# Attention scores in two passes instead of three: the high and low parts of q side by side on the partitions

## The chip, the cores and the metric

One core of a Trainium2 chip runs the whole kernel. The metric is device time in microseconds (us), the median of the runs shown; lower is better.

## The reference, cut to what matters

Input x has 4 batches of 1024 tokens with 256 features (4096 tokens in all); a context of 77 tokens per batch gives keys and values. The reference is a layer with cross attention and then a mixture of experts:

```
x = x + attention(layernorm(x), ctx, ctx, mask)      # 16 heads of 16
x = x + ffn(layernorm(x))                            # 8 experts, top 2, and a shared gated MLP
```

In the attention, `scores = q·k / 4` per head (16 products summed), a softmax over the 77 keys, then `p·v` and an output projection. Only the scores' matrix products change here.

## The kernel before, in words

**Precision.** Products that need more than one fast pass of TensorE split each fp32 operand into a high part (rounded to TensorE's fp32r type) and a low part (the rest), and add three passes: high·high, high·low, low·high (`PASSES`, L59; `product`, L1461).

**Stages.** The work of the first stage (to about 284 us) goes in steps `s` from -1 to 7, one for each group of 512 tokens (four tiles of 128 rows). Step `s` runs the attention of group `s` (`att`), the end of the attention and the routing of group `s-1` (`ffn`: output projection, second layernorm, gate, ranks), and the layernorm and q projection of group `s+1` (`front`). Step -1 has only the front, step 0 has no `ffn`, step 7 no `front`. Behind it come the shared MLP and the routed experts, which this change does not touch.

**Scores.** q is kept transposed in `qT`: for each half `c` of the 16 heads, 128 partitions hold 8 heads of 16 features, once the high part and once the low part. The keys stand in `kbd` as block-diagonal matrices: for each batch, half and part, 128 rows by 8 x 77 = 616 columns, where head h's columns are zero outside head h's 16 rows. DVE (VectorE) builds those of batch 0 (L1052), POOL (GpSimd) those of the others in step 0 (L650). For each tile, `scores` (L1500) fills three PSUM banks `SB` (6, 6 and 4 heads wide, so the second one takes its columns from both halves) with three passes each: 12 matmuls, six of 308 columns, three of 462, three of 154.

**The order on each engine** is written out by hand, one list for each engine, with semaphores between them:

- PE (TensorE), `step` L1594: scores of tile 0; transposes of the last group's attention (`attn_T`); scores 1; output projection (`out_proj`); transposes of the probabilities of tile 0 (`probs_T`, three parts); scores 2; P·V of tile 0 (`probs_V`); tile 1 likewise; transposes for the gate (`xn2_T`); scores 3; tile 2's `probs_T`; `gate_logits`; transposes of the next group's normalised x; `probs_V` of tile 2; first two parts of `probs_T` of tile 3; first half of the q projection (`q_half(0)`); `ranks`; third part of `probs_T` of tile 3; `q_half(1)`; `probs_V` of tile 3.
- ACT (ScalarE), L836: exponentials (`exp_tile`), copies of the transposed probabilities from PSUM (`probT_tile`), the high parts of everything that is split, layernorm's scaling. At the end of a step: `probT_tile(s, 3)`, then the two halves of q's high part (L890).
- DVE, L1203: softmax's maxima and subtractions (`softmax`, seven instructions a tile's banks), the low parts (`low`), layernorm statistics, the routing's small operations (`route_top`, `route_weights`, `route_pos`). At the end of a step: the two halves of q's low part (L1265), then `norm` of tile 3.

Three waits matter below. The transposed probabilities alternate between two PSUM banks, so the third part of a tile's `probs_T` needs the first part copied out, and `ranks`, which writes in one of these banks, waits for the same copy:

```python
if ffn:
    pt_ev.wait(pe, s, 3 * 3 + 2 - 2)     # L1652
    ranks(g, RKB)
```

`scores(s, 0)` waits for both halves of q's low part (L1502), and `norm` of tile 3 stands behind them on DVE (L1265, L1269). `q_half(0)` waits for both low halves of the transposed x (`xnT_lo`, L1646).

Of the kernel before, what the change touches and what calls it, by code (L numbers as in the profile page):

```python
# [14 lines left out]
P = 128  # L15
B, S, D = 4, 1024, 256
SK = 77
# [60 lines left out]
C_END = C_TAILID + 2 * E  # L78
# [16 lines left out]
def xattn_ffn_kernel(nc, x, ctxT, mask, mask_rows, wq, wk, wv, wo, bq, bk, bv, bo, gate, w13, w2, b13, b2,  # L95
# [7 lines left out]
    with ExitStack() as ctx:  # L103
# [43 lines left out]
        kval = sb1("kval", [P, DC, B, SK])  # L147
        kfill = sb1("kfill", [P, DC, B, SK])
# [129 lines left out]
        rowhead = cst[:, C_ROWH:C_ROWH + HH]  # L278
        headmask = cst[:, C_HEADM:C_HEADM + NCH * CH_HEADS]
# [301 lines left out]
        def _(pool):  # L581
# [46 lines left out]
            def keys_filled():  # L628
                pool.wait_ge(s_ksum, 1)
                made(nc.gpsimd.tensor_tensor(kmean[:, :, 1:B], ksum[:, :, 1:B],  # L630
                                             rcnt[:, 1:B].unsqueeze(1).broadcast_to([P, DC, n]), ALU.mult))
                made(nc.gpsimd.tensor_tensor(fill, inval[:, 1:B, :].unsqueeze(1).broadcast_to([P, DC, n, SK]),
                                             kmean[:, :, 1:B].unsqueeze(3).broadcast_to([P, DC, n, SK]), ALU.mult))
                made(nc.gpsimd.tensor_tensor(full, val, fill, ALU.add))
                made(nc.gpsimd.tensor_copy(hi, full))
                made(nc.gpsimd.tensor_tensor(lo, full, f32(hi), ALU.subtract))

# [110 lines left out]
        def _(act):  # L748
# [87 lines left out]
            def step(s, ffn, att, front):  # L836
# [146 lines left out]
        def _(dve):  # L983
# [63 lines left out]

            def other_sums():
                dve.wait_ge(s_kval, 1)
                nc.vector.reduce_sum(ksum[:, :, 1:B], kval[:, :, 1:B, :], axis=AX).then_inc(s_ksum, 1)  # L1050

            def key_blocks(c):  # L1052
                if c == 0:
                    dve.wait_ge(s_cst, 16)
                for hl, k in ((HI, khi), (LO, klo)):
                    last = nc.vector.tensor_tensor(
                        kbd[:, 0, hl, c, :].rearrange("p (h k) -> p h k", k=SK),
                        f32(k[:, c, 0, :]).unsqueeze(1).broadcast_to([P, HH, SK]),
                        rowhead.unsqueeze(2).broadcast_to([P, HH, SK]), ALU.mult)
# [76 lines left out]
            def route_top(g):  # L1136
# [5 lines left out]
                for t in range(TT):  # L1142
# [4 lines left out]
                                        ALU.subtract).then_inc(d_ok.sem, 1)  # L1147
                for t in range(TT):
                    last = nc.vector.max_index(topi[:, t, :], top[:, t, :], logits[:, t, :])
# [53 lines left out]
            def step(s, ffn, att, front):  # L1203
# [20 lines left out]
                if s == -1:  # L1224
                    first_keys()
                    weight_low(wq_sb, wq_raw, 1)
                elif front:
                    ln1(s + 1)
# [17 lines left out]
                if s == -1:  # L1246
                    key_blocks(0)
                    first_values()
# [88 lines left out]
            route_top(NG - 1)  # L1337
            route_weights(NG - 1)
# [115 lines left out]
        def _(pe):  # L1454
# [45 lines left out]
            def scores(s, t):  # L1500
                if t == 0:
                    q_lo.wait(pe, s)  # L1502
# [10 lines left out]
                n0, n1 = 6 * SK, HH * SK  # L1513
# [80 lines left out]
            def step(s, ffn, att, front):  # L1594
# [41 lines left out]
                if att:  # L1636
                    probs_V(s, 2)
                    probs_T(s, 3, (0, 1))
# [11 lines left out]
                if att:  # L1650
                    if ffn:
# [223 lines left out]
```

## Time and profile before

| | us |
|---|---|
| median of 3 runs (lowest, highest) | 623.62 (621.92, 624.73) |
| the profiled execution's own time | 624.39 |
| its span, first to last instruction | 622.6 |
| first matmul of the scores, in step 0 | 25.73 |
| first matmul of the scores, in step 7 | 255.66 |
| first matmul of the shared MLP, behind step 7 | 285.06 |

A row of the timeline gives the start from the beginning of the span, the duration, the engine, the line, the operation, the tile written and those read, the shape, and how many equal instructions were merged; in brackets stands how long the engine had been idle before it and what it waited for. PEld rows are TensorE's weight loads, which run beside its matmuls. The granted TensorE clock is full (1.00) in every step of the attention.

### The profile page before, as it was taken

The numbers are of one execution on the slowest core, as the hardware profiler recorded it, in microseconds if no ns is written. First come the engines' busy times: TensorE is split into PE (matmuls) and PEld (weight loads), VectorE is DVE, ScalarE is ACT, GpSimd is POOL, SyncE is SP. The second block draws the span as 40 slices with busy tenths as digits, with TensorE's granted clock in tenths as the row PEclk, the third lists the DMA queues.
The fourth block names the chain that finished last, engine by engine and source line by source line (L and its number), as shares of the span: only waits on it lengthen the run. The fifth ranks groups of instructions, "written<-read, shape, count | busy, mean of one in ns | idle before, by whom it ended". The sixth has DMA issues, their size and how long they took to land.

```text
span 622.6 us, 13463 instructions
## 1 busy us (share of the span) xinstructions
PE 595.0 (96%) x4000; PEld 528.9 (85%) x4000; DVE 483.5 (78%) x1172; ACT 312.2 (50%) x637; POOL 243.0 (39%) x354
## 2 busy tenths in 40 slices
PE   5899999999999999999999999999999999999997
PEld 3898898989989989898887888888888788878886
DVE  4796879797888878886587768888888788857665
ACT  3344557667575858576675434343344334422322
POOL 3449303526170707262627414444444444430000
PEclk9799999999999999999999999999999999999999
DMA  6301232525257525058559573333323333338993
GB/s 208 102 2 34 69 103 68 171 68 172 67 197 281 170 105 177 27 183 298 214 177 348 197 237 103 105 98 109 105 95 97 110 104 103 95 120 271 368 354 112
DMA packets 58859, 93.78 MB, mean 151 GB/s; under 512 B 5832, under 2 KB 48072, under 8 KB 56488
## 3 DMA queue, kind: packets, MB, share of 16 engines
q1 hardware_dynamic: 49648, 70.45, 34.3%
q0 software_dynamic: 7136, 19.96, 9.2%
q10 hardware_dynamic: 2008, 2.52, 1.2%
q8 instruction: 35, 0.57, 0.4%
q14 instruction: 32, 0.26, 0.1%
HBM read 54.09 MB, written 38.83 MB: 149 GB/s over the span
## 4 chain that ended last, share of the span: by engine, by line
PE 58%; DMA 14%; DVE 12%; issue 7%; ACT 7%; POOL 1%; SPq 1%; DVEq 0%; ACTq 0%; POOLq 0%
PE ps L1465 37%; DMA ys_scratch<-ye,yidx 10%; PE ps L1545 9%; PE ps L1534 5%; ACT xn L773 3%; PE ps L1458 3%; DMA xs<-xs_scratch 2%; DVE prob L1098 2%; PE ps L1588 2%; DVE attnT L1010 2%; DVE gf L1306 2%; PE ps L1751 1%; ACT we_sb L834 1%; PE ps L1494 1%; ACT probT L766 1%
## 5 line engine op out<-in xcount | busy, mean ns | idle before, releaser
L737 POOL DMA_INDIRECT ys_scratch<-ye,yidx x71 | 69.6, 981 | 111.1 <-DMA ys_scratch<-ye,yidx 80.3
L1465 PE MATMUL ps<-we_sb,xsT 128*128 x426 | 110.4, 394 | 0.7 <-issue 0.7
L1465 PE MATMUL ps<-x2t_sb,sw_sb 128*128 128x512 f32 (+1 forms) x384 | 93.0, 392 | 0.0
L1465 PEld LDWEIGHTS ps<-we_sb,xsT 128*128 128x128 f32 x426 | 75.2, 188 | 13.2 <-issue 0.8
L1465 PEld LDWEIGHTS ps<-x2t_sb,sw_sb 128*128 128x128 f32 x384 | 70.2, 188 | 13.4
L948 ACT ACTIVATE hT<-ps 128x256 fp32r<-128x256 f32 x71 | 27.3, 384 | 106.8 <-PE ps L1774 106.8
L675 POOL DMA_INDIRECT xs_scratch<-scaled,posi x64 | 67.2, 1050 | 26.3 <-issue 17.1
L1545 PE MATMUL ps<-vblk,probT 128*128 128x102 f32 x640 | 76.1, 274 | 0.0
L1545 PEld LDWEIGHTS ps<-vblk,probT 128*128 128x128 f32 x640 | 74.6, 192 | 0.7
L766 ACT ACTIVATE probT<-ps 128x512 f32<-128x512 f32 (+1 forms) x96 | 46.7, 522 | 46.6 <-PE ps L1534 46.3
L1384 DVE TENSOR_TENSOR hb<-ps,b_sb 128x512 f32<-128x512 f32 x71 | 49.1, 692 | 25.7 <-PE ps L1465 25.5
L1465 PE MATMUL ps<-we_sb,hT 128*128 x426 | 68.3, 296 | 0.3 <-DVE hT L1390 0.3
L1465 PE MATMUL ps<-kbd,qT 128*128 128x308 f32 (+2 forms) x384 | 68.0, 323 | 0.6
L1465 PEld LDWEIGHTS ps<-kbd,qT 128*128 128x128 f32 x384 | 55.9, 190 | 6.9 <-DVE prob L1098 5.0
L643 POOL TENSOR_SCALAR ve<-mv 128x4 f32<-128x4 f32 x16 | 3.6, 225 | 140.2 <-DVE mv L999 139.6
L1465 PEld LDWEIGHTS ps<-we_sb,hT 128*128 128x128 f32 x426 | 55.3, 189 | 0.6 <-issue 0.5
L1091 DVE TENSOR_REDUCE mx<-ps 128x6 f32<-128x462 f32 (+1 forms) x96 | 53.4, 576 | 2.8 <-PE ps L1465 1.6
L1465 PEld LDWEIGHTS ps<-sw_sb,gs 128*128 128x128 f32 x384 | 48.9, 190 | 6.9 <-DVE gs L1311 5.0
L1465 PE MATMUL ps<-sw_sb,gs 128*128 128x256 f32 x384 | 52.0, 285 | 2.6 <-DVE gs L1311 2.0
L1098 DVE TENSOR_TENSOR prob<-ps,mx 128x462 f32<-128x462 f32 (+1 forms) x96 | 52.4, 573 | 0.0
L1534 PE MATMUL ps<-cst,prob 128*128 128x128 f32 x320 | 46.5, 276 | 2.3 <-ACT probT L766 2.3
L758 ACT ACTIVATE prob<-prob 128x1232 f32<-128x1232 f32 x32 | 39.3, 1227 | 13.6 <-DVE prob L1098 12.7
(169 smaller groups left out, 1026.6 us busy)
## 6 DMA issues: line engine op xcount, KB each, us to landing
xs<-xs_scratch SPq DMA_DIRECT2D x71, 130.0 KB, 2.0
x2t_scratch<-x2T SPq DMA_DIRECT2D x8, 1024.0 KB, 4.4
x2t_sb<-x2t_scratch SPq DMA_DIRECT2D x7, 1024.0 KB, 8.5
xa<-in_x SPq DMA_DIRECT2D x8, 512.0 KB, 6.1
xr<-in_x SPq DMA_DIRECT2D x8, 512.0 KB, 4.7
x_scratch<-x SPq DMA_DIRECT2D x8, 512.0 KB, 3.2
we_sb<-in_w SPq DMA_DIRECT2D x8, 512.0 KB, 6.2
y_b<-ys_scratch SPq DMA_DIRECT2D x8, 512.0 KB, 6.3
```

What stands on the lines that cost most here:

```text
L675: pool.indirect_dma_start(xs_d, bass.IndirectOffsetOnAxis(posi[:, i:i + 1], 0), scaled[:, g % 2, i, :], None,).then_inc(scat.sem, 16)
L737: pool.indirect_dma_start(ys_d, bass.IndirectOffsetOnAxis(yidx[:, t % NY:t % NY + 1], 0), ye[:, j, :], None).then_inc(y_out[j].sem, 16)
L758: nc.scalar.activation(prob[:, t % 2, 0:HK], prob[:, t % 2, 0:HK], ACT.Exp).then_inc(exp_done.sem, 1)
L766: nc.scalar.activation(probT[:, 4 * j:4 * j + n, :], PTB[(3 * t + j) % 2][:, 0:n * P].rearrange("p (c t) -> p c t", t=P), ACT.Copy).then_i ...
L773: last = nc.scalar.activation(dst[:, t, :], src[:, t, :], ACT.Identity, bias=nm[:, t:t + 1], scale=rs[:, t:t + 1])
L948: nc.scalar.activation(hT[:, (j + 1) % 2, HI], ps[4 + (j + 1) % 2][:, 0:HID].rearrange("p (c t) -> p c t", t=P), ACT.Copy).then_inc(hT_hi. ...
L1091: nc.vector.reduce_max(mx[:, h0:h1], SB[j][:, 0:(h1 - h0) * SK].rearrange("p (h k) -> p h k", k=SK), axis=AX).then_inc(mx_done.sem, 1)
L1098: nc.vector.tensor_tensor(pr[:, h0:h1, :], SB[j][:, 0:(h1 - h0) * SK].rearrange("p (h k) -> p h k", k=SK), mx[:, h0:h1].unsqueeze(2).broad ...
L1384: nc.vector.tensor_tensor(hb[:, j, :], ps[2 + j % 2][:, :], b13_sb[:, e, :].rearrange("p a n -> p (a n)"), ALU.add).then_inc(hb_ok.sem, 1)
L1465: ins = nc.tensor.matmul(o, lhsT(a), rhs(b), start=first and n == 0, stop=last and n == len(PASSES) - 1, **kw)
L1534: last = nc.tensor.transpose(PTB[(3 * t + j) % 2][:, (ch % 4) * P:(ch % 4 + 1) * P], prob[:, t % 2, ch * P:(ch + 1) * P], ident)
L1545: last = nc.tensor.matmul(PVB[:, c0:c0 + VN], probT[:, ch, :], vblk[:, b, ch, :].rearrange("p a n -> p (a n)"), start=(ch == 0), stop=(ch ...
```

## The change

1. **Two passes.** `qT[:, g, c]` now belongs to a group `g` of four heads. The 64 partitions of the group itself hold the high part of its q, and the other 64 partitions hold the *low* part of the same four heads. `kbd`'s first matrix has the keys' high part in both places, so one pass gives high·high + low·high; its second matrix has the keys' low part only in the group's own rows, so the second pass gives high·low. A column range that spans both groups is split: a tile now takes ten matmuls, six of 308 columns and four of 154.
2. **q's parts in halves.** ACT writes each high half with two instructions on 64 partitions, DVE each low half with two, from one half of the partitions to the other.
3. **Keys.** `kvf` replaces `kval` and `kfill`: the high part of the keys, each half copied to both halves of the partitions (four copies on DVE for batch 0, four on POOL for the others). A constant of 8 columns is added.
4. **Order.** PE runs `q_half(0)` ahead of the first two parts of `probs_T(s, 3)`. ACT runs q's first high half ahead of `probT_tile(s, 3)`, the second behind it. DVE puts the end of `route_top` (`route_index`, L1148 to L1158) behind the low parts of x, and `route_pos` between the two low halves of q. `scores(s, 0)` waits for q's first half only, and for the second before its second bank's second half. In step -1 the key blocks of batch 0 stand behind the first values.

The core of the diff:

```diff
+                for g, src in enumerate(HALVES):
+                    for dst in HALVES:
+                        made(nc.gpsimd.tensor_copy(kvf[dst, g, :, 1:B, :].bitcast(F32R), kT[src, :, 1:B, :]))
...
                 for c in range(DC):
-                    for hl, k in ((HI, khi), (LO, klo)):
-                        last = nc.gpsimd.tensor_tensor(
-                            kbd[:, b, hl, c, :].rearrange("p (h k) -> p h k", k=SK),
-                            f32(k[:, c, b, :]).unsqueeze(1).broadcast_to([P, HH, SK]),
-                            rowhead.unsqueeze(2).broadcast_to([P, HH, SK]), ALU.mult)
+                    nc.gpsimd.tensor_tensor(
+                        kbd[:, b, HI, c, :].rearrange("p (g h k) -> p g h k", g=2, k=SK),
+                        kvf[:, :, c, b, :].unsqueeze(2).broadcast_to([P, 2, HH // 2, SK]),
+                        rowhead4.unsqueeze(3).broadcast_to([P, 2, HH // 2, SK]), ALU.mult)
...
@@ ACT, step
-                if att:
+                if att and not front:
                     probT_tile(s, 3)
                 if front:
                     s_done.wait(act, s)
...
                     for c in range(DC):
+                        if c and att:
+                            probT_tile(s, 3)
                         q_done.wait(act, s + 1, c)
-                        nc.scalar.activation(qT[:, HI, c, :], GB[c][:, :], ACT.Identity,
-                                             bias=bq_sb[:, c:c + 1]).then_inc(q_hi.sem, 1)
+                        for g, r in enumerate(HALVES):
+                            last = nc.scalar.activation(qT[r, g, c, :], GB[c][r, :], ACT.Identity,
+                                                        bias=bq_sb[r, c:c + 1])
+                        last.then_inc(q_hi.sem, 1)
...
@@ DVE, step
+            def first_keys_twice():
+                for g, src in enumerate(HALVES):
+                    for dst in HALVES:
+                        last = nc.vector.tensor_copy(kvf[dst, g, :, 0, :].bitcast(F32R), kT[src, :, 0, :])
+                link(last)
...
                 if ffn:
                     route_top(s - 1)
+                    if not front:
+                        route_index(s - 1)
                 if front:
                     low(s + 1, xnT, GB, xnT_hi, xnT_lo)
...
+                if ffn and front:
+                    route_index(s - 1)
...
-                if ffn:
+                if ffn and not front:
                     route_pos(s - 1, RKB)
                 if front:
                     for c in range(DC):
-                        if s == -1 and c == 1:
-                            key_blocks(1)
+                        if ffn and c:
+                            route_pos(s - 1, RKB)
                         q_hi.wait(dve, s + 1, c)
-                        nc.vector.scalar_tensor_tensor(qT[:, LO, c, :], GB[c][:, :], bq_sb[:, c:c + 1],
-                                                       f32(qT[:, HI, c, :]), ALU.add, ALU.subtract
-                                                       ).then_inc(q_lo.sem, 1)
+                        for g, r in enumerate(HALVES):
+                            last = nc.vector.scalar_tensor_tensor(qT[HALVES[1 - g], g, c, :], GB[c][r, :],
+                                                                  bq_sb[r, c:c + 1], f32(qT[r, g, c, :]),
+                                                                  ALU.add, ALU.subtract)
+                        last.then_inc(q_lo.sem, 1)
                 if att:
                     norm(s, 3)
...
@@ PE, scores
                 def score(o, half, c0, c1):
-                    return product(o, lambda hl: qT[:, hl, half, t * P:(t + 1) * P],
-                                   lambda hl: kbd[:, b, hl, half, c0:c1].rearrange("p a n -> p (a n)"))
+                    g = c0 // (HH // 2 * SK)
+                    for hl in (HI, LO):
+                        ins = nc.tensor.matmul(o, qT[:, g, half, t * P:(t + 1) * P],
+                                               kbd[:, b, hl, half, c0:c1].rearrange("p a n -> p (a n)"),
+                                               start=hl == HI, stop=hl == LO)
+                    return ins
...
-                score(SB[0][:, 0:n0], 0, 0, n0).then_inc(s_done.sem, 1)
+                score(SB[0][:, 0:nh], 0, 0, nh)
+                score(SB[0][:, nh:n0], 0, nh, n0).then_inc(s_done.sem, 1)
                 sub_done.wait(pe, s, 3 * (t - 1) + 1)
                 score(SB[1][:, 0:n1 - n0], 0, n0, n1)
+                if t == 0:
+                    q_lo.wait(pe, s)
                 score(SB[1][:, n1 - n0:n0], 1, 0, 2 * n0 - n1).then_inc(s_done.sem, 1)
...
@@ PE, step
                 if att:
                     probs_V(s, 2)
-                    probs_T(s, 3, (0, 1))
...
                     q_half(0)
                 if att:
+                    probs_T(s, 3, (0, 1))
                     if ffn:
                         pt_ev.wait(pe, s, 3 * 3 + 2 - 2)
                         ranks(g, RKB)
```

## Rows read from the trace of the kernel before

**Rows 1.** The page, part 1: busy time, share of the span and instructions by engine

```profile
PE 595.0 (96%) x4000; PEld 528.9 (85%) x4000; DVE 483.5 (78%) x1172; ACT 312.2 (50%) x637; POOL 243.0 (39%) x354
```

**Rows 2.** Windows, one step: stretch, length, busy us (count) of PE, PEld, DVE, ACT, POOL

```profile
157.20:190.02 32.82, 32.04 (x251) 29.58 (x251) 27.50 (x82) 22.10 (x42) 13.85 (x20) 1.00 0.47 165
```

**Rows 3.** Timeline of PE, narrow stretches inside the scores of one tile

```profile
157.91 0.46 PE L1465 MATMUL ps<-kbd,qT 128*128 128x154 f32 x3
...
158.21 0.91 PE L1465 MATMUL ps<-kbd,qT 128*128 128x308 f32 x5
```

**Rows 4.** Timeline, all engines, from the second half of q's projection on

```profile
153.57 1.64 PE L1465 MATMUL ps<-xnT,wq_sb 128*128 128x512 f32 x6
...
155.25 0.69 ACT L890 ACTIVATE qT<-ps,bq_sb 128x512 fp32r<-128x512 f32 x1 [0.43 <-PE ps L1465]
...
155.32 1.40 DVE L1265 SCALAR_TENSOR_TENSOR qT<-ps,bq_sb,qT 128x512 fp32r<-128x512 f32 x2
...
157.20 2.07 PE L1465 MATMUL ps<-kbd,qT 128*128 128x462 f32 x12
...
157.46 0.26 DVE L1115 RECIPROCAL rsum<-ps 128x16 f32<-128x16 f32 x1 [0.74 <-PE ps L1545]
```

**Rows 5.** Groups by form, 11 to 30 us: name, shape, count, busy us, mean ns, idle

```profile
L773 ACT ACTIVATE xn<-xa,nm,rs 128x256 f32<-128x256 f32 x4 | 2.1, 587 | 0.5 <-POOL nm L648 0.5
...
L813 ACT ACTIVATE vb<-ps 77x256 f32<-77x256 f32 x4 | 1.2, 386 | 0.0
...
L1265 DVE SCALAR_TENSOR_TENSOR qT<-ps,bq_sb,qT 128x512 fp32r<-128x512 f32 x2 | 1.5, 751 | 1.6 <-ACT qT L890 1.6
...
L1067 DVE TENSOR_TENSOR vb<-vb,bv_sb 77x256 f32<-77x256 f32 x1 | 0.4, 411 | 0.0
```

**Rows 6.** Timeline, DVE and weight loads, between `norm` of tile 3 and of tile 0

```profile
157.75 0.42 DVE L1119 TENSOR_TENSOR attn<-ps,rsum 128x256 f32<-128x256 f32 x1
...
162.70 2.81 PEld L1465 LDWEIGHTS ps<-wo_sb,attnT 128*128 128x128 f32 x24 [0.38 <-DVE attnT L1010]
...
170.86 0.26 DVE L1115 RECIPROCAL rsum<-ps 128x16 f32<-128x16 f32 x1 [0.37 <-PE ps L1545]
```

**Rows 7.** Window, from `norm` of tile 3 to the end of tile 2's softmax, columns as above

```profile
157.45:174.53 17.08, 16.63 (x128) 15.24 (x127) 16.25 (x42) 11.30 (x22) 5.37 (x9) 1.00 0.20 62
```

**Rows 8.** Timeline of DVE, the gate's low part

```profile
176.40 1.29 DVE L1010 TENSOR_TENSOR x2T<-ps,x2T 128x512 fp32r<-128x512 f32 x2 [1.05 <-ACT x2T L792]
```

**Rows 9.** Timeline, all engines, the end of the step

```profile
180.67 1.23 ACT L758 ACTIVATE prob<-prob 128x1232 f32<-128x1232 f32 x1
...
181.81 0.36 ACT L766 ACTIVATE probT<-ps 128x256 f32<-128x256 f32 x1
...
182.07 1.07 ACT L792 ACTIVATE xnT<-ps 128x512 fp32r<-128x512 f32 x2
...
182.78 1.27 DVE L1010 TENSOR_TENSOR xnT<-ps,xnT 128x512 fp32r<-128x512 f32 x2
...
184.45 1.09 ACT L766 ACTIVATE probT<-ps 128x512 f32<-128x512 f32 x2 [1.18 <-PE ps L1534]
...
184.60 1.64 PE L1465 MATMUL ps<-xnT,wq_sb 128*128 128x512 f32 x6
...
186.08 0.19 PE L1553 MATMUL ps<-sel,tri_b 128*128 128x32 bf16 x1
...
186.39 1.64 PE L1465 MATMUL ps<-xnT,wq_sb 128*128 128x512 f32 x6
```

**Rows 10.** Timeline, step 0: first maxima, first `norm`, last exponential, second half of q

```profile
26.64 1.40 DVE L1091 TENSOR_REDUCE mx<-ps 128x6 f32<-128x462 f32 x2 [1.59 <-PE ps L1465]
...
40.04 0.26 DVE L1115 RECIPROCAL rsum<-ps 128x16 f32<-128x16 f32 x1 [0.44 <-PE ps L1545]
...
50.06 1.23 ACT L758 ACTIVATE prob<-prob 128x1232 f32<-128x1232 f32 x1 [0.66 <-DVE prob L1098]
...
55.07 1.64 PE L1465 MATMUL ps<-xnT,wq_sb 128*128 128x512 f32 x6
```

More of the change, by code:

```diff
@@ L77 @@
 C_TAILID = C_IDS + 2 * TT
-C_END = C_TAILID + 2 * E
+C_ROW4 = C_TAILID + 2 * E
+C_END = C_ROW4 + HH
 class Event:
@@ L146, in xattn_ffn_kernel @@
         kraw = sb1("kraw", [P, DC, B, SK])
-        kval = sb1("kval", [P, DC, B, SK])
-        kfill = sb1("kfill", [P, DC, B, SK])
+        kvf = sb1("kvf", [P, 2, DC, B, SK])
+        kval, kfill = kvf[:, 0], kvf[:, 1]
         kT = sb1("kT", [P, DC, B, SK])
@@ L278, in xattn_ffn_kernel @@
         rowhead = cst[:, C_ROWH:C_ROWH + HH]
+        rowhead4 = cst[:, C_ROW4:C_ROW4 + HH].rearrange("p (g h) -> p g h", g=2)
+        HALVES = (slice(0, P // 2), slice(P // 2, P))
         headmask = cst[:, C_HEADM:C_HEADM + NCH * CH_HEADS]
@@ L651, in kbd_blocks @@
                 for c in range(DC):
-                    for hl, k in ((HI, khi), (LO, klo)):
-                        last = nc.gpsimd.tensor_tensor(
-                            kbd[:, b, hl, c, :].rearrange("p (h k) -> p h k", k=SK),
-                            f32(k[:, c, b, :]).unsqueeze(1).broadcast_to([P, HH, SK]),
-                            rowhead.unsqueeze(2).broadcast_to([P, HH, SK]), ALU.mult)
+                    nc.gpsimd.tensor_tensor(
+                        kbd[:, b, HI, c, :].rearrange("p (g h k) -> p g h k", g=2, k=SK),
+                        kvf[:, :, c, b, :].unsqueeze(2).broadcast_to([P, 2, HH // 2, SK]),
+                        rowhead4.unsqueeze(3).broadcast_to([P, 2, HH // 2, SK]), ALU.mult)
+                    last = nc.gpsimd.tensor_tensor(
+                        kbd[:, b, LO, c, :].rearrange("p (h k) -> p h k", k=SK),
+                        f32(klo[:, c, b, :]).unsqueeze(1).broadcast_to([P, HH, SK]),
+                        rowhead.unsqueeze(2).broadcast_to([P, HH, SK]), ALU.mult)
                 last.then_inc(s_kbd, 1)
@@ L1054, in key_blocks @@
                     dve.wait_ge(s_cst, 16)
[L1055 to L1059, printed above, removed]
+                nc.vector.tensor_tensor(
+                    kbd[:, 0, HI, c, :].rearrange("p (g h k) -> p g h k", g=2, k=SK),
+                    kvf[:, :, c, 0, :].unsqueeze(2).broadcast_to([P, 2, HH // 2, SK]),
+                    rowhead4.unsqueeze(3).broadcast_to([P, 2, HH // 2, SK]), ALU.mult)
+                last = nc.vector.tensor_tensor(
+                    kbd[:, 0, LO, c, :].rearrange("p (h k) -> p h k", k=SK),
+                    f32(klo[:, c, 0, :]).unsqueeze(1).broadcast_to([P, HH, SK]),
+                    rowhead.unsqueeze(2).broadcast_to([P, HH, SK]), ALU.mult)
                 if c == DC - 1:
@@ L1147, in route_top, with route_index @@
                                         ALU.subtract).then_inc(d_ok.sem, 1)
+            def route_index(g):
                 for t in range(TT):
@@ L1226, in step @@
                     weight_low(wq_sb, wq_raw, 1)
+                    first_keys_twice()
                 elif front:
@@ L1246, in step @@
                 if s == -1:
+                    first_values()
                     key_blocks(0)
-                    first_values()
+                    key_blocks(1)
                     link(nc.vector.tensor_copy(base[:, :], cap8))
@@ L1337, in _ @@
             route_top(NG - 1)
+            route_index(NG - 1)
             route_weights(NG - 1)
@@ L1501, in scores @@
                 if t == 0:
-                    q_lo.wait(pe, s)
+                    q_lo.wait(pe, s, 0)
                 if isinstance(s, int) and s < GB_B * 2 and s % GB_B == 0 and t == 0:
@@ L1507, in score @@
                 def score(o, half, c0, c1):
-                    return product(o, lambda hl: qT[:, hl, half, t * P:(t + 1) * P],
-                                   lambda hl: kbd[:, b, hl, half, c0:c1].rearrange("p a n -> p (a n)"))
+                    g = c0 // (HH // 2 * SK)
[4 more added lines that the diff above has]
+                    return ins
                 if isinstance(s, int) and s == 0 and t == 0:
                     pe.wait_ge(s_vraw, B)
-                n0, n1 = 6 * SK, HH * SK
+                n0, n1, nh = 6 * SK, HH * SK, HH // 2 * SK
                 sub_done.wait(pe, s, 3 * (t - 1))
-                score(SB[0][:, 0:n0], 0, 0, n0).then_inc(s_done.sem, 1)
+                score(SB[0][:, 0:nh], 0, 0, nh)
+                score(SB[0][:, nh:n0], 0, nh, n0).then_inc(s_done.sem, 1)
                 sub_done.wait(pe, s, 3 * (t - 1) + 1)
                 score(SB[1][:, 0:n1 - n0], 0, n0, n1)
+                if t == 0:
+                    q_lo.wait(pe, s)
                 score(SB[1][:, n1 - n0:n0], 1, 0, 2 * n0 - n1).then_inc(s_done.sem, 1)
@@ L1835 @@
     consts[:, C_ROWH:C_ROWH + HH] = (row // DK)[:, None] == np.arange(HH)
+    consts[:, C_ROW4:C_ROW4 + HH] = (row % (P // 2) // DK)[:, None] == np.arange(HH) % (HH // 2)
     pair = (np.arange(NCH) * P)[None, :] + row[:, None]
```

## The prediction, made before the changed kernel was run

> **What bounds the kernel now.** I read the page first, then a window for one step, then the timeline of that step engine by engine, and last the forms of the instructions that the change halves. The page says that PE is busy for 96% of the span [rows 1], which invites the reading "every matmul less is time less". The window of a middle step already speaks more softly: of 32.82 us PE is busy 32.04, but DVE is busy 27.50 as well [rows 2]. In the timeline the reader should look for who starts late because of whom. From `norm` of tile 3 to the end of tile 2's softmax DVE works 16.25 of 17.08 us [rows 7]; it waits 0.37 for P·V in front of `norm` of tile 0, while PE's weight loads for the output projection wait 0.38 for DVE [rows 6]. Later DVE waits 1.05 for ACT's high part of the gate's input [rows 8]. At the step's end ACT runs a chain without a break: exponential, last copy of tile 2's probabilities, high parts of x, then DVE's low parts, then q [rows 9]. So a step is a loop of latencies through DVE and ACT that PE only just fills: two bounds lie nearly on top of each other, and this change relieves one and loads the other.
>
> **What the scores save on PE.** In one tile three 462-column matmuls take 157.20 to 157.91, three of 154 columns take 157.91 to 158.21, that is 0.10 each, and those of 308 columns follow each other every 0.15: five of them last 0.91 from 158.21 on, all six last to the end of the tile's row at 157.20 + 2.07 = 159.27, which is 1.06 [rows 3, 4]. Before: 0.71 + 0.30 + 6 x 0.15 = 1.9. After: 6 x 0.15 + 4 x 0.10 = 1.3. That is some 0.55 a tile, 2.1 to 2.2 a step of four tiles, 17 for all eight steps with scores. This is the most that the change can bring.
>
> **What the halves cost.** Instructions are split over partitions, not over columns. ACT needs 386 ns for 77 partitions x 256 [rows 5] and 360 ns for 128 x 256 [rows 9]; DVE needs 411 ns for 77 x 256 [rows 5] and 420 ns for 128 x 256 [rows 6]. So I take a half of 64 partitions at the full price; the lower bound is half the price (nothing in the rows shows it), the upper one, for DVE's writes to the other half of the partitions, which no row shows, twice the price. A pair on ACT: 0.69 for the last one [rows 4], and 0.59 for the one ahead, since four Identity instructions of 587 ns each take 2.1 [rows 5], each giving up 0.10 to the next. So 1.28 in place of 0.69. A pair on DVE: 1.40, as two such instructions stand back to back now [rows 4], in place of 0.75 [rows 5].
>
> **The boundary between steps.** `q_half(1)` starts at 153.57, ACT's second high half at 155.25, both low halves run to 156.72, the scores start at 157.20 behind P·V, and `norm` of tile 3 at 157.46 when P·V's result is there [rows 4]. After: ACT's pair 155.25 to 156.53, DVE's pair 156.56 to 157.97. The scores still start at 157.20: they need only q's first half up to the middle of the second bank, 2 x 0.15 + 4 x 0.10 = 0.7 later, so at 157.90, and PE waits 0.1 at most, which nobody notices. But `norm` stands behind the pair on DVE: 158.00 in place of 157.46, 0.54 late, and attention's transposes, the softmax of tile 0 and all that DVE does next stand behind it.
>
> In the rows the two low halves overlap by 0.10 (1.40 for twice 0.75) [rows 4, 5]. The Trainium skill has a rule that speaks against this for the new pairs: VectorE: DVE Perf Modes, section "Two Vector instructions with no wait between them", by which an instruction starts only when all earlier Vector ones have finished if its input or output begins in another group of 32 partitions than the last one's. The new pairs do just that, so by the rule a pair is 1.50, each step 0.1 longer, and the sum below 0.7 higher; no run here shows such a pair yet.
>
> **The step's first half.** Of the 17.08 us DVE idles 0.83 [rows 7], 0.37 of it for P·V [rows 6], which now comes earlier; some 0.2 goes with the second bank of scores 0. So the 0.54 is swallowed to between -0.29 and +0.54; I take 0, that is, the faster scores 0, 1 and 2 pay for the later `norm` and leave nothing. PE waits more instead: for the subtractions of tile 0 ahead of scores 1 and for the output projection. From there the exponential of tile 2 on ACT, the gate's high part and DVE's low part (the 1.05 wait [rows 8]) hold softmax 3 where it was, whatever scores 3 save.
>
> **The step's end.** Exponential 3 starts at 180.67, the copy at 181.81, x's high parts run 182.07 to 183.14, the low ones 182.78 to 184.05, `q_half(0)` starts at 184.60, the ranks at 186.08, `q_half(1)` at 186.39 [rows 9]. DVE's new order brings little: the low parts wait for the high ones anyway and end at about 183.97. PE has its transposes of x and P·V 2 done early and waits, then starts `q_half(0)` at 184.02, ahead of the transposes that covered this wait. Its result is with ACT 1.68 later, as 153.57 to 155.25 [rows 4]: 185.70. Now ACT runs its pair *ahead* of `probT_tile(s, 3)`: the first copy starts at 185.70 + 1.28 - 0.10 = 186.88 and takes 0.60 (half of 1.09 is the spacing [rows 9]). The ranks and the third part of the transposes need that copy, so PE stands still from about 186.4 to 187.52, in place of 186.08: 1.44 late. `q_half(1)` follows by the same 0.31: 187.83. With 0.06 from the first half, a step with `ffn` and `front` becomes 34.2 in place of 32.82, **+1.4**. There are six, steps 1 to 6: +8.4.
>
> **The rest.** Step 0 has no routing: exponential 3 at 50.06, `q_half(1)` at 55.07, 5.01 apart [rows 10]; the same new chain takes 7.1 (187.52 - 180.67 = 6.85 to the copy's end, as above, and about 0.26 for the third part of the transposes), +2.1. Its DVE does gain from the scores (waits of 1.59 and 0.44 [rows 10], the faster picks of values behind them): about 1.1. So +1.0. Step 7 has no q to make: 0. Step -1: the four key copies lie in DVE's wait for x; the extra 0.59 and 0.66 of the last pair lie in the 1.59 that DVE waits for the first scores [rows 10], else +1.25. POOL's four copies, 2.3 by estimate, end long before step 2 needs the blocks, and the 8 columns of constants ride in one DMA: 0. Nothing behind step 7 changes but its start.
>
> **Sum:** 8.4 + 1.0 = +9.4 on the profiled execution's 624.39 gives 633.8. That execution is 0.8 above the median of 623.62, so the forecast is **633.0**.
>
> **The rivals.**
> - *PE sets the step* (faster). Place: every step's first half. If DVE had room, the scores' 2.1 would come off each step and only PE's new stand of about 1.15 for the copy would be given back: 0.95 x 7, and 2.1 in step 7, about -9: **615**. It decides if DVE has over 2 us of idle time that earlier matmuls can remove; for it speaks PE's 96%, against it 0.83 of idle in 17 us and PE waiting for DVE [rows 6, 7]. Even with ACT's copy out of the way it would not pass 607. Chance 0.13.
> - *Halves cost half.* Pairs then cost as now, `norm` is not late, the end of the step is late by 0.8 only: about +0.65 a step, +0.4 in step 0: **628**. Against it the rows of 77 partitions. Chance 0.11.
> - *Writing across the partitions costs double* on DVE: +1.4 more at each of seven boundaries: **643**. Chance 0.06.
> - *The change does not do what it says*, the short matmuls being bound by their weight loads: 0.10 for 154 columns is already that, and is in the sum; since PE does not set the step, the time would stay as forecast. No chance of its own.
> - Gains and losses cancel within 0.5%, if the first half of the step gives back about a microsecond more than I grant it: 0.08.
>
> **Numbers.** The forecast keeps 0.62, with +0.3 a step of doubt either way: 630.5 to 635.5, and the rule's 0.7 and step 0's doubt widen it to 638.5. With the case of halves (628) and a part of the last one the range is 624.5 to 638.5. The runs before spread by 0.25% to either side, so about 0.5% (620.5 to 626.7) is what a measurement can tell from no change. Slower: 0.62 + 0.11 + 0.06 = 0.79; same 0.08; faster 0.13.
>
> **What would show it.** Right: steps 1 to 6 at 34.2 with PE busy under 30; ten score matmuls in 1.3; a wait of PE for ACT's `probT` copy of about 1.1 ahead of the ranks, and for x's low part ahead of `q_half(0)`; `norm` of tile 3 starting behind q's low pair, not behind P·V; pairs of 1.3 on ACT and 1.4 to 1.5 on DVE; no wait for the second half of q inside the scores. Wrong: steps shorter than 32.8, DVE idle more than before between `norm` of tile 3 and softmax 2, halves at 0.35, or a late copy that PE does not wait for.

## The result and the profile after

The changed kernel takes 643.57 us (median; 641.59 to 646.76) beside 622.97 (621.92 to 624.73) for the kernel before: a ratio of 1.0333, 95% interval 1.0283 to 1.0382. It is slower, as forecast, but by some 20 us where 9.4 were forecast, and outside the range. The profiled execution took 643.87, its span is 642.1.

The page of the changed kernel, busy times by engine and the granted clock in 40 slices:

```profile
PE 589.2 (92%) x3936; PEld 522.5 (81%) x3936; DVE 496.4 (77%) x1192; ACT 323.7 (50%) x653; POOL 244.7 (38%) x358
...
PEclk9889998999999998999999999999999999999999
```

PE lost 64 matmuls and 5.8 us of busy time [rows 1]; DVE and ACT gained 12.9 and 11.5. In the row of the clock, each 8 hides a short stretch at half the clock. The windows show it (columns: stretch, its length, busy us and count of PE, PEld, DVE, ACT, POOL, then granted clock, DMA share, GB/s):

```profile
167.28:201.85 34.57, 30.68 (x243) 28.13 (x243) 28.66 (x85) 23.56 (x44) 13.86 (x20) 1.00 0.50 179
...
96.53:132.70 36.17, 32.29 (x243) 29.74 (x243) 28.97 (x85) 23.56 (x44) 13.86 (x20) 0.95 0.30 103
...
96.53:102.53 6.00, 4.57 (x31) 3.62 (x30) 5.92 (x13) 2.31 (x4) 0.00 (x0) 1.00 0.00 0
102.53:106.97 4.44, 4.44 (x25) 4.44 (x25) 3.49 (x7) 3.21 (x9) 0.00 (x0) 0.62 0.01 4
24.17:31.20 7.03, 5.52 (x44) 5.15 (x44) 6.96 (x13) 1.24 (x1) 5.11 (x8) 1.00 0.01 2
31.20:38.00 6.80, 6.80 (x34) 6.80 (x34) 5.81 (x14) 1.19 (x2) 0.00 (x0) 0.50 0.00 0
...
132.70:138.70 6.00, 4.57 (x31) 3.60 (x30) 5.92 (x13) 2.31 (x4) 0.00 (x0) 1.00 0.00 0
```

The first row is a middle step at full clock: 34.57 in place of 32.82 [rows 2], with PE idle for 3.89 where it was idle for 0.78. Four of the six middle steps look like it (34.51 to 34.58). Steps 2 and 6 take 36.17 and 36.19: part of them ran at half the clock.

Adding up the span, 642.1 against 622.6: to the first scores -1.56 (24.17 for 25.73); step 0 +4.88 (37.85 for 32.97); steps 1, 3, 4 and 5 together +6.96; steps 2 and 6 +6.67; from step 7's scores to the shared MLP +1.13 (30.53 for 29.40); all behind that +1.41. The last stretch is the same code in every kernel here and came out between 336.0 and 344.2 in the traces of this study (337.5 before, 338.9 here), so nothing is put down to it.

The middle step in the timeline, from the last half of q's projection on; the columns are those of [rows 4]:

```profile
163.65 1.64 PE L1498 MATMUL ps<-xnT,wq_sb 128*128 128x512 f32 x6
...
165.33 1.38 ACT L902 ACTIVATE qT<-ps,bq_sb 64x512 fp32r<-64x512 f32 x2 [1.01 <-PE ps L1498]
...
166.81 1.51 DVE L1296 SCALAR_TENSOR_TENSOR qT<-ps,bq_sb,qT 64x512 fp32r<-64x512 f32 x2 [1.69 <-ACT qT L902]
...
168.35 0.26 DVE L1137 RECIPROCAL rsum<-ps 128x16 f32<-128x16 f32 x1
168.38 0.84 PE L1543 MATMUL ps<-kbd,qT 128*128 128x308 f32 x4 [0.16 <-DVE qT L1296]
...
170.76 0.74 PE L1543 MATMUL ps<-kbd,qT 128*128 128x308 f32 x4 [0.54 <-DVE prob L1120]
...
173.27 3.01 PE L1498 MATMUL ps<-wo_sb,attnT 128*128 128x256 f32 x24 [0.53 <-DVE attnT L1023]
...
176.92 1.53 PE L1543 MATMUL ps<-kbd,qT 128*128 128x308 f32 x10
...
190.74 1.23 ACT L767 ACTIVATE prob<-prob 128x1232 f32<-128x1232 f32 x1 [0.65 <-DVE prob L1120]
...
194.10 1.66 PE L1498 MATMUL ps<-xnT,wq_sb 128*128 128x512 f32 x6 [0.60 <-DVE xnT L1023]
...
195.85 1.38 ACT L902 ACTIVATE qT<-ps,bq_sb 64x512 fp32r<-64x512 f32 x2 [2.53 <-PE ps L1498]
...
197.26 1.09 ACT L775 ACTIVATE probT<-ps 128x512 f32<-128x512 f32 x2
...
197.91 0.19 PE L1593 MATMUL ps<-sel,tri_b 128*128 128x32 bf16 x1 [1.28 <-ACT probT L775]
...
198.22 1.64 PE L1498 MATMUL ps<-xnT,wq_sb 128*128 128x512 f32 x6
```

Read the brackets on PE from top to bottom: PE waits for q's second half inside the scores (0.16), for the subtractions of tile 0 (0.54), for the output projection's input (0.53), for x's low part (0.60), and 1.28 for the first copy of tile 3's probabilities, which now stands behind q's pair on ACT. Against the start of `q_half(1)`, `norm` of tile 3 comes 4.70 later (forecast: 4.43), exponential 3 27.09 (27.10), `q_half(0)` 30.45 (30.45), the ranks 34.26 (33.95), the next `q_half(1)` 34.57 (34.26).

What the scores saved is there. The groups by line of the same step, with the one of before's step behind it in a fence of its own:

```profile
L1543 PE MATMUL ps<-kbd,qT 128*128 128x308 f32 (+1 forms) x40 | 6.6, 304 | 0.9 <-DVE prob L1120 0.7 <-DVE qT L1296 0.2
```

```profile
L1465 PE MATMUL ps<-kbd,qT 128*128 128x308 f32 (+2 forms) x48 | 8.6, 324 | 0.1
```

8.6 became 6.6: 2.0 a step, where 2.1 to 2.2 were forecast. PE's busy time as a whole fell by less, 1.36 (32.04 to 30.68), and the step did not get even that.

### The profile page after: what moved, and what is told of

Its sections match the earlier page's. It is cut to its first block, busy times and chain, and to the rows that moved or that the text cites. A ratio compares the mean times of both kernels' runs of the same rounds, so it can differ in the third digit from the quotient of the medians.

```text
span 642.1 us, 13376 instructions
## 1 busy us (share of the span) xinstructions
PE 589.2 (92%) x3936; PEld 522.5 (81%) x3936; DVE 496.4 (77%) x1192; ACT 323.7 (50%) x653; POOL 244.7 (38%) x358
## 4 chain that ended last, share of the span: by engine, by line
PE 29%; DVE 6%; DMA 5%; issue 5%; ACT 3%; POOL 1%; SPq 1%; DVEq 0%; POOLq 0%; ACTq 0%
PE ps L1498 26%; DMA ys_scratch<-ye,yidx 3%; DMA xs<-xs_scratch 2%; PE ps L1791 2%; DVE gf L1338 1%; PE ps L1814 1%; ACT we_sb L843 1%; ACT gs L919 1%; DVE gs L1343 1%; POOL ys_scratch L746 1%; SPq L491 0%; DVE hb L1417 0%; ACT ga L911 0%; DVE r_b L1468 0%; DVE ye L1437 0%
## 5 line engine op out<-in xcount | busy, mean ns | idle before, releaser
L1498 PEld LDWEIGHTS ps<-we_sb,xsT 128*128 128x128 f32 x426 | 75.2, 188 | 13.2 <-issue 0.9
L684 POOL DMA_INDIRECT xs_scratch<-scaled,posi x64 | 65.8, 1029 | 26.3 <-issue 17.1
L775 ACT ACTIVATE probT<-ps 128x512 f32<-128x512 f32 (+1 forms) x96 | 46.9, 522 | 34.3 <-PE ps L1574 33.8
L1543 PE MATMUL ps<-kbd,qT 128*128 128x308 f32 (+1 forms) x320 | 53.5, 307 | 6.3 <-DVE prob L1120 5.1
L1543 PEld LDWEIGHTS ps<-kbd,qT 128*128 128x128 f32 x320 | 43.8, 192 | 10.3 <-DVE prob L1120 7.9
```

The source lines that it names most:

```text
L684: pool.indirect_dma_start(xs_d, bass.IndirectOffsetOnAxis(posi[:, i:i + 1], 0), scaled[:, g % 2, i, :], None,).then_inc(scat.sem, 16)
L775: nc.scalar.activation(probT[:, 4 * j:4 * j + n, :], PTB[(3 * t + j) % 2][:, 0:n * P].rearrange("p (c t) -> p c t", t=P), ACT.Copy).then_i ...
L1498: ins = nc.tensor.matmul(o, lhsT(a), rhs(b), start=first and n == 0, stop=last and n == len(PASSES) - 1, **kw)
L1543: ins = nc.tensor.matmul(o, qT[:, g, half, t * P:(t + 1) * P], kbd[:, b, hl, half, c0:c1].rearrange("p a n -> p (a n)"), start=hl == HI, s ...
```

## The experiments

"Step" is a middle step at full clock, from the first scores of one group to those of the next. Every ratio is to the kernel before, run beside it on the same chip (622.97 to 625.17 there).

| kernel | passes | q's parts | order | step | us | ratio (95%) |
|---|---|---|---|---|---|---|
| before | 3 | whole | old | 32.82 | 622.97 | 1 |
| after | 2 | halves | new | 34.57 | 643.57 | 1.0333 (1.0283 to 1.0382) |
| e4_halves_only | 3 | halves | old | 34.36 | 637.67 | 1.0196 (1.0135 to 1.0256) |
| e9_halves_split_wait | 3 | halves | old, split wait | 33.74 | 633.48 | 1.018 (1.013 to 1.023) |
| e1_old_order | 2 | halves | old, split wait | 32.69 | 631.27 | 1.0106 (1.0071 to 1.0141) |
| e2_order_only | 3 | whole | new | 33.77 | 631.02 | 1.0113 (1.0056 to 1.0169) |
| e5_copy_first | 2 | halves | new, one copy moved | 33.8 | 636.32 | 1.0179 (1.0138 to 1.0221) |
| e3_dummy_pass | 2, one twice | halves | new | 35.2 to 35.3 | 645.69 | 1.0315 (1.0249 to 1.0381) |
| e8_after_clock_held | 2 + idle work | halves | new | 34.57 | 636.57 | 1.0231 (1.0196 to 1.0266) |
| e6_clock_held | 2 + idle work | halves | old, split wait | 32.7 | 623.74 | 0.9993 (0.9975 to 1.0012) |
| e7_q_sooner | 2 + idle work | halves | a third one | 32.38 | 619.75 | 0.9931 (0.9907 to 0.9955) |
| e10_three_passes_sooner | 3 | whole | the third one | 32.83 | 624.46 | 1.0015 (0.9988 to 1.0041) |

**e1_old_order**: two passes and halves, but the order of before on PE, ACT and DVE; only the split wait and the changed step -1 are kept.

```diff
-                if att and not front:
+                if att:
                     probT_tile(s, 3)
...
-                        if c and att:
-                            probT_tile(s, 3)
...
                     probs_V(s, 2)
+                    probs_T(s, 3, (0, 1))
```

> Two passes and q in halves as changed, but PE, ACT and DVE in the order of before (only the scores' split wait for q stays). Theory (a loop through DVE and ACT sets the step; the new order costs it about 1 us a step at the copy of tile 3's probabilities, the doubled low half of q the rest): middle steps 32.8 to 33.2 us, against 34.57 as changed and 32.82 before; the wait of PE ahead of the ranks gone; about 624 to 628, more if the clock falls. Rival (the two passes pay once PE is not held at the ranks): middle steps about 31.5, about 613. Rival (the halves alone cause the loss): middle steps stay at 34.4 or more, about 641.

The step is 32.69, a little under the 32.8 to 33.2 expected: with the old order the two-pass scores cost nothing in a step, and gain next to nothing. Yet the whole, 631.27, is slower than before and than the 624 to 628 expected at full clock. Its trace has the half clock between 26.4 and 40.1 us (step 0: 37.54), and steps 4, 5 and 7, at 34.33, 34.29 and 31.62, have a stretch of it each.

**e2_order_only**: the kernel before with the new order and the split wait; three passes, q whole.

```diff
-                if att:
+                if att and not front:
                     probT_tile(s, 3)
...
+                        if c and att:
+                            probT_tile(s, 3)
...
-                    probs_T(s, 3, (0, 1))
...
                     q_half(0)
                 if att:
+                    probs_T(s, 3, (0, 1))
```

> Three passes and q in whole halves as before, but PE, ACT and DVE in the new order with the split wait. Theory: with one ACT instruction of 0.69 ahead of the copy in place of 1.38 the ranks are 0.7 to 0.8 us late, and norm of tile 3 is not late: middle steps about 33.5 us, about 629. Rival (the halves cause the whole loss): middle steps 32.8, 623. Rival (the order causes the whole loss): middle steps 34.5, 636 or more.

The step is 33.77: +0.95 from the order alone, a little over the 33.5 expected. PE on the timeline waits for ACT's copy ahead of the ranks, which it did not before [rows 9]:

```profile
188.41 0.19 PE L1566 MATMUL ps<-sel,tri_b 128*128 128x32 bf16 x1 [0.45 <-ACT probT L766]
```

**e3_dummy_pass**: the changed kernel with its high pass run twice, so that PE's saving is given back.

```diff
+                    nc.tensor.matmul(o, qT[:, g, half, t * P:(t + 1) * P],
+                                     kbd[:, b, HI, half, c0:c1].rearrange("p a n -> p (a n)"),
+                                     start=True, stop=True)
                     for hl in (HI, LO):
```

> As changed, with the high pass of every score run once more and overwritten, which gives PE back exactly the columns that the change removed, and five more matmuls a tile. Theory (PE does not set the step, and the three clock drops come with its idle time): middle steps unchanged at 34.5 to 34.8 us, the half clock gone from steps 0, 2 and 6 or rarer, so 637 to 641, not slower than as changed. Rival (PE sets the step): 2.1 us more a step, 36.7, about 660.

+0.65 a step: most of the extra work runs where PE would stand idle. "PE sets the step" falls. But it was not free, as the theory had it (34.5 to 34.8). As expected, the extra work kept the clock: no stretch of this trace before the end is at half clock, step 0 is shorter than in the changed kernel (36.32 for 37.85) in spite of more work, and the whole, 645.69, is level with the changed kernel's 643.57, though 344.2 of its traced span lie in the stretch that no kernel here touches (338.9 there). The 637 to 641 expected were missed.

**e4_halves_only** and **e9_halves_split_wait**: the kernel before with ACT's and DVE's parts of q in halves, without and with the split wait.

```diff
-                        nc.scalar.activation(qT[:, HI, c, :], GB[c][:, :], ACT.Identity,
-                                             bias=bq_sb[:, c:c + 1]).then_inc(q_hi.sem, 1)
+                        for r in (slice(0, P // 2), slice(P // 2, P)):
+                            last = nc.scalar.activation(qT[r, HI, c, :], GB[c][r, :], ACT.Identity,
+                                                        bias=bq_sb[r, c:c + 1])
+                        last.then_inc(q_hi.sem, 1)
```

and for e9, on top of it:

```diff
                 if t == 0:
-                    q_lo.wait(pe, s)
+                    q_lo.wait(pe, s, 0)
...
                 score(SB[1][:, 0:n1 - n0], 0, n0, n1)
+                if t == 0:
+                    q_lo.wait(pe, s)
```

> As before, with only q's high and low halves written by two instructions of 64 partitions each, in the old places. Theory: ACT pair 1.38, DVE pair 1.5; q's low part ends about 1.9 us later, PE waits about 1.4 for it ahead of the scores and norm of tile 3 starts 1.1 late; middle steps 33.5 to 34.0 us, about 629 to 632. Rival (halves hide behind P.V): middle steps 32.8, 623.

> As e4_halves_only (three passes, halves, old order), with the scores' wait for q split in two as in the change. Theory (with DVE as the bound the removed pass is worth little by itself, some 0.3 to 0.7 us a step, as the pass put back cost 0.65): middle steps 33.0 to 33.4 us, so that most of the 1.67 between e4 and e1 is the split wait. Rival (the passes themselves are worth it): 34.1 or more.

Both came out longer than the theory said: 34.36 (33.5 to 34.0 expected) and 33.74 (33.0 to 33.4; the rival's 34.1 is missed too). So halves cost 1.54 a step, and 0.92 when the scores need not wait for the second half; the split wait is worth 0.62. Two passes, e9 to e1, are worth 1.05 of PE's 2.0.

**e5_copy_first**: the changed kernel with the first copy of tile 3's probabilities ahead of q's first high pair on ACT.

```diff
-                        if c and att:
-                            probT_tile(s, 3)
+                        if att:
+                            probT_tile(s, 3, (1, 2) if c else (0,))
```

> As changed, with one thing moved on ACT: the first copy of tile 3's probabilities goes ahead of q's first high pair, the other two stay behind it. Theory (the copy behind the 1.38 pair holds PE at the ranks): the copy starts about 1 us sooner, the ranks and q's second half with it, a little of it lost again because the last two copies now stand closer to the second pair: middle steps about 33.7 us in place of 34.57, about 636 to 638. Rival (the wait at the ranks is covered by something else that is late): 34.4 or more.

33.75 to 33.83: as expected, some 0.8 of the step was that copy's place on ACT. The whole, 636.32, is within the 636 to 638 expected, though the half clock is not gone: step 0 has it for longer (26.0 to 39.6 us; 38.93), and step 7 has a stretch of it (31.96).

**e6_clock_held** and **e8_after_clock_held**: e1 and the changed kernel, each with idle matmuls of 256 columns where PE waits; nobody reads their result.

```diff
+            def idle_work(bank, n):
+                for _ in range(n):
+                    nc.tensor.matmul(bank[:, 0:D], wq_sb[:, HI, 0, 0:P], wq_sb[:, HI, 0, :], start=True, stop=True)
...
+                    idle_work(PVB, 4)
                     scores(s, 1)
+                    idle_work(PVB, 3 if ffn else 8)
```

> As e1_old_order (two passes, halves, the old order), with idle matmuls of 256 columns into PSUM banks that are free, where PE waits: 4 ahead of the wait for q's second half, 4 ahead of scores 1, 3 behind them (8 in step 0), 6 ahead of the first scores. Theory (e1's loss against before is the half clock in steps 0, 4, 5 and behind step 7, and comes with PE's idle stretches): no half clock in the attention, all middle steps 32.6 to 32.9 us, step 0 about 33, 622 to 626, level with before. Rival (the clock falls for another reason, or the idle work delays the scores): drops stay, or steps of 33.2 and more, 628 or above.

> The changed kernel with nothing changed but idle work on PE: 256-column matmuls of q's weights, whose result nobody reads, where PE waits (4 ahead of scores 1 and 3 more ahead of the output projection, 4 inside scores 0 and 6 ahead of step 0). Theory (the layout and the order cost 1.75 in every step, and the half granted clock comes on top): no stretch at half clock in the attention, all of steps 1 to 6 at 34.5 to 34.7, step 0 at 35.5 to 36.5 in place of 37.85, and 637 to 640 in all, some 5 less than the changed kernel. Rival (the half clock is no more than a sign of the stalls and costs nothing of its own): steps as in the changed kernel's trace, 643. Second rival (the idle work itself is in PE's way, now that the order puts it in other gaps): steps over 35, no gain.

The windows of three steps of e8:

```profile
162.72:197.28 34.56, 31.68 (x255) 29.43 (x254) 28.66 (x85) 23.56 (x44) 13.84 (x20) 1.00 0.48 177
197.28:231.85 34.57, 31.69 (x256) 29.45 (x254) 28.66 (x85) 23.56 (x44) 13.83 (x20) 1.00 0.55 190
231.85:266.43 34.58, 31.69 (x255) 29.43 (x254) 29.80 (x86) 24.50 (x45) 13.85 (x20) 1.00 0.26 93
```

PE does 1.0 more in each step, no step is longer, and none of the attention is at half clock; step 0 takes 35.06, a little under what the theory gave. e8 takes 636.57, the changed kernel 643.57; their ratios to before, 1.0231 and 1.0333, have intervals that just do not meet. So some 6 to 7 us of the 20 were the clock; some 13 are there at full clock. In e6 the same work takes e1 from 1.0106 to 0.9993: **two passes in the old order, with the clock held, are level with before.**

**e7_q_sooner** and **e10_three_passes_sooner**: q's first high part on ACT goes ahead of the third copy alone, and the ranks get a place in a score bank's free columns, so that they wait for no copy; in e7 with two passes on top of e6, in e10 with the three passes and whole parts of before, the split wait, and no idle work. The diff is e10's.

```diff
-        RKB = PTB[1][:, 2 * P:2 * P + (TT + 1) * E]
+        RKB = SB[2][:, 320:320 + (TT + 1) * E]
...
-                    probT_tile(s, 3)
+                    probT_tile(s, 3, (0, 1) if front else (0, 1, 2))
...
+                        if c and att:
+                            probT_tile(s, 3, (2,))
...
-                        pt_ev.wait(pe, s, 3 * 3 + 2 - 2)
+                        sub_done.wait(pe, s)
                         ranks(g, RKB)
```

> As e6_clock_held, with q's first high pair on ACT ahead of the third copy of tile 3 alone (the first two stay ahead of it), and the ranks in the free part of the third score bank, so that neither they nor route_pos wait for these copies. Theory (DVE's double low half ahead of norm sets the start of the next step): the low halves end about 0.5 us sooner, middle steps 32.1 to 32.4 us, 618 to 622, a little faster than before. Rival (something else bounds the step at 32.7): no change from e6.

> The kernel before with the order of the best variant so far (q's first high half on ACT ahead of the third copy alone, the ranks in the free part of the third score bank so that nothing of the routing waits for the copies, the split wait for q's second half), but with three passes and q in whole halves. Theory (two passes and their price nearly cancel, 1.05 less against 0.92 more in a step; the order is what gains): a middle step of 32.3 to 32.6 and 619 to 622.5, as good as the two-pass variant's 32.38 and 619.75. Rival (the two passes do earn something once nothing of the routing stands in PE's way, since three passes keep PE busy for 32.04 of each step): 32.6 to 32.8, 622 to 624. Second rival (three passes and whole halves are simply better): under 32.3, below 619.

One step of each in the windows, e7 first:

```profile
154.09:186.48 32.39, 31.36 (x254) 29.36 (x254) 28.74 (x85) 23.57 (x44) 13.85 (x20) 1.00 0.46 166
```

```profile
154.23:187.06 32.83, 32.04 (x252) 29.59 (x251) 27.59 (x82) 22.10 (x42) 13.84 (x20) 1.00 0.48 165
```

e7 beats the kernel before by 0.45 to 0.93%, as expected. e10 shows that this order gives nothing to three passes, whose step stays at 32.83 with PE busy 32.04 (my theory there, 32.3 to 32.6, falls; the rival comes nearest, a little over its 32.6 to 32.8 and 622 to 624). Two passes in halves, with the idle work, are worth 0.45 a step, then, once neither ACT's queue nor the routing stands in PE's way. In e7's timeline q's first pair no longer has the long copies behind it, only the short third one:

```profile
150.40 1.38 ACT L902 ACTIVATE qT<-ps,bq_sb 64x512 fp32r<-64x512 f32 x2 [0.81 <-PE ps L1491]
...
151.81 0.39 ACT L775 ACTIVATE probT<-ps 128x256 f32<-128x256 f32 x1
151.88 1.51 DVE L1289 SCALAR_TENSOR_TENSOR qT<-ps,bq_sb,qT 64x512 fp32r<-64x512 f32 x2 [0.71 <-ACT qT L902]
```

**The middle step, taken apart.** From 32.82: halves with the split wait +0.92 (e9), two passes -1.05 (e1), the new order +1.88 (after): +1.75. The order alone cost 0.95 with whole parts (e2). Of the 1.88, some 0.8 is the first copy's place on ACT (e5); the other 1.1 was not split further (PE's order, DVE's order of the routing).

## Why the prediction was wrong in size

- **A step is a loop through DVE and ACT that PE only fills: held.** In each step PE was busy 1.36 less and idle 3.1 more. The rival "PE sets the step" (615) fell: by e3, giving PE its work back costs 0.65 a step, so in the new order the saving is worth no more than that. But PE was not far below: in the old order two passes do bring 1.05 (e1 beside e9).
- **Halves at the full price: held.** By form, the ACT halves take 682 ns each, the DVE halves 750: a half has the price of the whole [rows 5]. "Halves cost half" (628) fell, and so did "writing across the partitions costs double": DVE's halves take 750 in e4 too, where nothing crosses. That this rival's 643 is the time that was measured is chance.
- **Step +1.4: the mechanism held, the term was 1.75.** ACT's pair takes 1.38 where 1.28 was taken, and the copy behind it starts when the pair is done, where the forecast let them overlap by 0.10. With 0.07 more from the projection to ACT and 0.04 in the handovers, that makes the ranks 0.31 later. `norm` is 0.27 later: 0.10 from ACT's pair, 0.10 from DVE's, which takes 1.51 where 1.40 was taken, and 0.07 between the two. The forecast's chain alone gives 34.26; the 0.06 that it takes off "from the first half" has no row and does not go with the 0 that it takes there. That 0 came out (exponential 3 at 27.09 for 27.10) though `norm` was later than forecast; since it was picked between -0.29 and +0.54, that is partly luck.
  On DVE the trace agrees with the Trainium skill, VectorE: DVE Perf Modes, section "Two Vector instructions with no wait between them": where an instruction's input or output begins in another group of 32 partitions than the last one's, it starts only when all earlier ones have finished. The 1.51 is the 1.50 worked out by that rule.
- **No term for the granted clock: this is the step that failed most.** It was full in steps 0 to 7 of before, and the forecast let it stay so. It saw PE get waits of half a microsecond to a microsecond and costed them as waits alone. The trace shows the price behind them: the output projection takes 4.61 in step 2 (next fence), where it takes 3.01 in the middle step above. Steps 2 and 6 lost 1.6 each; step 0, with the half clock from 31.2 to 38.0, 2.8 (37.85 against 35.06 in e8); e8 puts the whole at 6 to 7 us.

```profile
102.53 4.61 PE L1498 MATMUL ps<-wo_sb,attnT 128*128 128x256 f32 x24 [0.53 <-DVE attnT L1023]
```

- **Step 0 +1.0: missed twice.** The chain at its end did lengthen as worked out: 7.38 from exponential 3 to `q_half(1)` (7.1 forecast, 5.01 before). But the gain of 1.1 ahead of it was not there: with the clock held (e8) exponential 3 starts 24.06 after the first scores, 24.33 before. The scores now start while DVE still makes the second half of q, so the first maxima start 1.53 after them, 0.91 before; the pair sits in the wait whose end was booked as gain. That is +2.1, and the clock makes it +4.9.
- **Step -1 at 0: missed, and hidden by the clock.** The first scores come 1.56 sooner, at 24.17 for 25.73, but the kernel before is at half clock there from 17.0 to 23.8. At full clock all the way, and with the split wait in all four, three passes start them at 22.66 (e10) and 22.74 (e2), two passes at 23.90 (e1) and 24.00 (e8): some 1.2 later. The 1.59 that DVE waited for the first scores [rows 10], in which the pairs were to be hidden, is 0.66 in e10.
- **Step 7 at 0: +1.13.** Its place was not foreseen: one of DVE's splits of the shared weights ran beside an addition on POOL (last section).
- **What was to be seen in the profile.** There: PE's waits for the copy (1.28 for 1.1) and for x's low part (0.60), `norm` behind the low pair, the scores' saving. Not there: steps at 34.2; PE busy under 30 (30.68); no wait for q's second half inside the scores (0.16, because the pairs are longer than taken).

With the clock held (e8) the traced executions stand 10.1 apart (spans of 632.7 and 622.6) for +9.4 in the forecast; by the medians it is 13.2, e8's traced execution being its fastest. The 10.1 split into +10.4 for six steps (8.4 forecast), +2.1 for step 0, +0.3 for step 7, -1.7 ahead of the first scores (the half clock of before's step -1) and -0.9 behind.

## What to carry to other kernels

Where an engine at 96% is fed by a loop through other engines, cutting its work first makes holes: cost the change by the loop, and then ask what the holes do to the clock, since here a stretch at half clock cost as much again as the waits ahead of it (1.6 us in step 2, behind 1.4 of waits). Splitting an instruction over the partitions doubled its price on ACT and DVE (a half takes 682 and 750 ns, the whole 687 and 750), so it pays only where the pair is off the loop or the queue behind it is cleared, as in e7. An edit that brings a layout and an order at once should be timed in its parts: here the layout in the old order was level in the step (32.69 for 32.82) and the order cost 1.88.

## What the runs showed of the hardware that was not expected

**The clock falls in a busy stage.** TensorE went from 2.4 to 1.2 GHz inside steps whose longest wait for another engine was 1.28 us (steps 2 and 6) or 1.38 (step 0). Ahead of the drop in step 2 it was busy 4.57 of 6.00 us with waits of 0.16 to 0.54, ahead of that in step 0 5.52 of 7.03 (windows above); in the step behind step 2 the same stretch, also 4.57 of 6.00, kept the full clock. So the stretch alone does not decide it, and what does was not settled. The Trainium skill, TensorE: Matmul & The Clock Gate, section "A second HAM failure mode: psum-queue depth-cycling", tells of an engine that goes back and forth between its clock levels because it idles briefly but often between groups of matmuls. The short waits ahead of the drops here fit that, but no run varied them alone.

What is shown is the remedy. Of the kernels traced, all three with two passes and nothing in the gaps (the changed kernel, e1, e5) fell to 1.2 GHz in the attention, and none of the four did in which PE has work there (the idle work of e6, e7 and e8, the dummy pass of e3). Of the five with three passes one fell, e4, at the start of step 0, where the scores had waited 2.56 for q. One execution of each was traced; e8's others reach 641.20, and what they lost is not known.

**DVE and POOL shut each other out.** In step 7 of the changed kernel the timeline has:

```profile
288.99 2.37 POOL L707 TENSOR_TENSOR xr<-xr,bo_sb 128x1024 f32<-128x1024 f32 x1 [2.48 <-DMA xr<-in_x]
...
289.87 2.57 DVE L1221 TENSOR_TENSOR sw_sb<-w_raw,sw_sb 128x1024 fp32r<-128x1024 f32 x1
...
291.29 1.20 POOL L673 CAST posi<-posf 128x8 int32<-128x8 f32 x1
```

and that of the kernel before:

```profile
270.49 2.35 POOL L698 TENSOR_TENSOR xr<-xr,bo_sb 128x1024 f32<-128x1024 f32 x1 [1.47 <-DMA xr<-in_x]
...
272.79 0.19 POOL L664 CAST posi<-posf 128x8 int32<-128x8 f32 x1
272.91 1.21 DVE L1197 TENSOR_TENSOR sw_sb<-w_raw,sw_sb 128x1024 fp32r<-128x1024 f32 x1
```

Before, POOL's addition had just ended and DVE's split took 1.21. After, DVE's split started inside the addition and took 2.57, and POOL's next conversion, inside DVE's, took 1.20 in place of 0.19. In seven other kernels of the study (e1, e2, e3, e5, e6, e8, e10) the two overlapped by more or less, and DVE's split took 1.28 to 2.34; each time, as here, it ended 1.08 or 1.09 after the addition. So it waited for the addition's end, and did not run at a lower rate. That is what the Trainium skill, SBUF — State Buffer, section "SBUF: two separate sides", says of the port pair that the two engines share: one holds it for a whole instruction, the other is blocked. No run moved the addition, and step 7 does not follow this wait alone: in e2, whose split took 1.35, it is 29.40 as before, and in e9, whose splits took 1.23 at most, it is 30.31. That the 1.13 is this wait is argued, not shown.
